# Layer 1's norms and token rows made in layer 0's feed-forward tiles, its scan interleaved with the last products, its weights loaded one slice earlier

### What is the reference?

```python
xn = layernorm(x)                                  # layer 0
s = causal_attention(xn, Wq, bq, Wk, bk, Wv, bv)   # 16 heads of 64
h = silu(fp4_linear(xn, w_gate)) * fp4_linear(xn, w_up)     # 2816 wide
x = x + s * silu(fp4_linear(h, w_down))            # fp4 of weights and activations, blocks of 16
xn = layernorm(x)                                  # layer 1
z = xn / sqrt(mean(xn * xn) + 1e-5) * norm_w
a, c, d = (sigmoid(z @ W.T) for A, C, D);  b = z @ B_w.T    # A has a bias
hs = c * scan(a, d * b)             # along the sequence: h[t] = a[t] * h[t-1] + (d * b)[t]
s = hs @ out_w.T + out_b + xn
t = xn / sqrt(mean(xn * xn) + 1e-6) * norm_weight
moe = sum over the top 2 of 8 experts of softmax weight * (gelu(t @ w1.T + b1) @ w2.T + b2)
x = x + s * silu(xn + moe)
```

### What does the change do?

Layer 1 becomes a generator that layer 0's program calls at chosen places; both share one set of small constants, and the barrier is gone. In each feed-forward tile, `mix` also takes the statistics of the new rows on VectorE and makes the norm coefficients on GpSimd; `rows` and `token_rows`, two tiles later in program order, make z and t and store them in memory. gg, st and xm have one buffer in place of two. z comes back transposed by DMA, twelve tiles while the last tile is worked on and the last four one by one. The scattered rows' zeros are written during the feed-forward. The first chunk of the scan is put ahead of the last down products. The scan's weights are loaded four tiles at a time one slice ahead and scaled between chunks. The first x tile is quantized among the attention's units. At the end ScalarE applies Silu in place of Sigmoid and a GpSimd product, VectorE makes the last addition in place of GpSimd, and the output weights are loaded in two halves before the last slice of the scan. Lines around the named operations are left out.

```diff
+    UNITS.insert(len(UNITS) - 5, ("x", 0, 0, 0))
...
+                if u + 1 < NU and UNITS[u + 1][0] == "x":
+                    x_ = row[(u + 1) % 3]
+                    after(A, k_rl[u + 1])
+                    k_xin[0] = done_by(A.activation(x_[:], x_[:], AF.Identity,
+                                                    bias=c0[:, 0:1], scale=rstd[:, 0:1]),
+                                       p.sed)
...
+                if kind == "x":
+                    k_xq[0] = k_qfree[n] = done_by(Y.dma_start_transpose(
+                        out=xqT[0][:].rearrange("p (j c) -> p j c", j=ND), in_=q[:]),
+                        p.qbo[n % 3], 16)
...
+            V.tensor_tensor(gg[:], gg[:], st[:], ALU.mult)
             V.drain()
-            k_mx[t] = done_by(V.tensor_tensor(g_, g_, xm[t % 2][:], ALU.add), p.ved)
+            k_mx[t] = done_by(V.tensor_tensor(gg[:], gg[:], xm[:], ALU.add), p.ved)
+            V.drain()
             after(Y, k_mx[t])
-            k_x1[t] = done_by(Y.dma_start(out=x1_h.ap()[t * 128:(t + 1) * 128, :], in_=g_),
-                              p.x1o[t % 2], 16)
+            k_x1[t] = given["x1", t] = done_by(Y.dma_start(
+                out=x1_h.ap()[t * 128:(t + 1) * 128, :], in_=gg[:]), p.x1o0, 16)
+            V.bn_stats(bst[:, 0:6], gg[:, 0:512])
+            V.bn_stats(bst[:, 6:12], gg[:, 512:1024])
+            V.drain()
+            k = done_by(V.bn_aggr(mv1[:, 2 * t:2 * t + 2], bst[:, 0:12]), p.ved)
+            V.drain()
+            mean, var = mv1[:, 2 * t:2 * t + 1], mv1[:, 2 * t + 1:2 * t + 2]
+            r_, c_, q_ = rstd1[:, t:t + 1], c01[:, t:t + 1], rq[:, t:t + 1]
+            one2 = [list(nn[:].ap[0]), [0, 2]]
+            after(G, k, k_kon, k_xr1.get(t - 1))
+            k = done_by(G.tensor_tensor(r_, var, kon[:, 0:1], ALU.add), p.pod)
+            after(G, k)
+            k = done_by(G.tensor_tensor(r_, r_, kon[:, 2:3], ALU.pow), p.pod)
...
+            G.tensor_tensor(cf[:, 0:2],
+                            AP(r_.tensor, r_.offset, [list(r_.ap[0]), [0, 2]]), nn[:, 2:4], ALU.mult)
+            k_cf[t] = done_by(G.tensor_tensor(cf[:, 2:4],
+                                              AP(c_.tensor, c_.offset, [list(c_.ap[0]), [0, 2]]),
+                                              nn[:, 2:4], ALU.mult), p.pod)
+            k = done_by(G.tensor_tensor(q_, nn[:, 0:1], nn[:, 2:3], ALU.mult), p.pod)
+            after(G, k)
+            given["rq"] = done_by(G.tensor_tensor(q_, q_, nn[:, 3:4], ALU.mult), p.pod)
...
+        def rows(t):
+            after(A, k_cf[t], k_zs.get(t - 1))
+            k = done_by(A.activation(zb[:], gg[:], AF.Identity, bias=cf[:, 2:3],
+                                     scale=cf[:, 0:1]), p.sed)
+            after(Y, k)
+            k_zs[t] = given["z", t] = done_by(Y.dma_start(
+                out=dram["z"].ap()[t * 128:(t + 1) * 128, :], in_=zb[:]), p.zst0, 16)
+            after(A, k_xf.get(t - 1))
+            k_xr1[t] = done_by(A.activation(xr[:], gg[:], AF.Identity, bias=cf[:, 3:4],
+                                            scale=cf[:, 1:2]), p.sed)
+            given["rows", t] = k_xr1[t]
+
+        def token_rows(t):
+            after(V, k_xr1[t], k_ts.get(t - 1))
+            if t == 0:
+                after(V, (p.nwl0, 16))
+            k_xf[t] = done_by(V.tensor_tensor(tb[:], xr[:], nw2b[:], ALU.mult), p.ved)
+            after(Y, k_xf[t])
+            k_ts[t] = given["t", t] = done_by(Y.dma_start(
+                out=dram["t"].ap()[t * 128:(t + 1) * 128, :], in_=tb[:]), p.tst0, 16)
...
+        for t in range(1, 4):
             load_xr(t)
-        norm_x(0)
-        run(quant_x(0))
         norm_x(1)
-        for t in range(NT + 1):
-            live = t < NT
-            if live:
-                gate_up(t, 0)
+        next(nxt)
+        for t in range(NT):
+            end = t == NT - 1
+            gate_up(t, 0)
             if t >= 1:
                 run(quant_h(t - 1, 2))
-            if live:
-                load_sx(t)
-                gate_up(t, 1)
-                if t + 1 < NT:
-                    run(quant_x(t + 1))
-                    norm_x(t + 2)
-                gate_up(t, 2)
-                run(quant_h(t, 0))
-            if live:
-                gate_up(t, 3)
-                g1 = quant_h(t, 1)
-                part(g1, 3.0)
+            if t >= 2:
+                rows(t - 2)
+            gate_up(t, 1)
+            given["gu", 1] = k_gu[t, 1]
+            if t >= 2:
+                token_rows(t - 2)
+            if end:
+                next(nxt)
+            if t + 1 < NT:
+                run(quant_x(t + 1))
+                norm_x(t + 2)
+            gate_up(t, 2)
+            given["gu", 2] = k_gu[t, 2]
+            if end:
+                next(nxt)
+            run(quant_h(t, 0))
+            gate_up(t, 3)
+            given["gu", 3], given["h", 3] = k_gu[t, 3], k_h[t, 3]
+            g1 = quant_h(t, 1)
+            part(g1, 3.0)
             if t >= 1:
                 down(t - 1, 0)
-            if live:
-                gate_up(t, 4)
-                run(g1)
+            gate_up(t, 4)
+            given["h", 4] = k_h[t, 4]
+            run(g1)
+            if end:
+                next(nxt)
             if t >= 1:
                 down(t - 1, 1)
-            if live:
-                gate_up(t, 5)
+            gate_up(t, 5)
             if t >= 1:
                 mix(t - 1)
+            load_sx(t)
+            if 1 <= t < (SLOTS // 128 + 3) // 4:
+                next(nxt)
+        run(quant_h(NT - 1, 2))
+        rows(NT - 2)
+        next(nxt)
+        token_rows(NT - 2)
+        down(NT - 1, 0)
+        down(NT - 1, 1)
+        given["dn"] = k_dn[NT - 1]
+        given["g"] = k_g[NT - 1, 1]
+        mix(NT - 1)
+        rows(NT - 1)
+        token_rows(NT - 1)
+        for _ in nxt:
+            pass
...
+        for r in range(0, SLOTS // 128, 4):
+            n = min(4, SLOTS // 128 - r)
+            k_fill = done_by(A.dma_start(
+                out=xs_rows[:, r:r + n, :],
+                in_=AP(zr.tensor, zr.offset, [list(zr.ap[0]), [0, n], [1, D]])), p.zfs, 16)
+            yield
...
+        k_zT = {}
+        for g in range(3):
+            after(Y, l0["z", 4 * g + 3], l0["gu", 1])
+            k_zT[g] = done_by(Y.dma_start_transpose(
+                out=zT[:].rearrange("p (j s) -> p j s", j=ND)[:, :, g * 512:(g + 1) * 512],
+                in_=z_h.ap()[g * 512:(g + 1) * 512, :]), p.zld[g], 16)
...
+        load_w(0, l0["gu", 2])
+        yield
...
+        chunk(0, 0)
+        load_w(1)
+        yield
+
+        for i in range(12, NT):
+            after(Y, l0["z", i])
+            k_zT[3] = done_by(Y.dma_start_transpose(
+                out=zT[:].rearrange("p (j s) -> p j s", j=ND)[:, :, i * 128:(i + 1) * 128],
+                in_=z_h.ap()[i * 128:(i + 1) * 128, :]), p.zld3, 16)
+        after(Y, l0["t", NT - 1], l0["x1", NT - 1])
+        k_tall = done_by(Y.dma_start(
+            out=tall[:].rearrange("p (t d) -> p t d", d=D),
+            in_=t_h.ap().rearrange("(t p) d -> p t d", p=128)), p.tal, 16)
...
+        after(G, l0["dn"])
         for i in range(4):
             load_piece()
-        stats(0)
-        for g in range(4):
-            if g < 3:
-                stats(g + 1)
-            rows(g)
-
+        for ch in range(1, 4):
+            chunk(0, ch)
+            scale_w(1, ch - 1)
+        scale_w(1, 3)
...
+        load_w(2)
+        chunk(1, 0)
+        after(V, k_lg, l0["rq"])
...
+        chunk(1, 1)
         rkp = pq[7]
-        after(T, k_m)
+        after(T, k_m, k_tri)
...
+        after(G, k_pos, k_fill, k_tall)
         for tc in range(NT):
...
+        for w in range(2):
+            scale_w(2, w)
+        for ch in range(2, 4):
+            chunk(1, ch)
+            scale_w(2, ch)
+        for nk in range(2, K0):
+            load_w(nk + 1)
             for ch in range(4):
...
+                chunk(nk, ch)
+                scale_w(nk + 1, ch)
         k_first = k_hT[(n_ch[0] - 1) % 2]
-
-
-        k_xT = {}
-
-        k_mm1 = {}
+        k_wfree = k_wm[K0, 3]
...
+                after(Y, k_mm1.get(e - 2), k_sc if e == 0 else None,
+                      k_first if e < 2 else None)
...
-            k = done_by(A.activation(gb1[r][:], g_, AF.Sigmoid), p.sed)
-            after(G, k)
-            k_gy[tc] = gb_free[tc] = done_by(G.tensor_tensor(g_, g_, gb1[r][:], ALU.mult),
-                                             p.pod)
+            k_gy[tc] = gb_free[tc] = done_by(V.scalar_tensor_tensor(
+                g_, gb1[r][:], wt2[:, tc:tc + 1], g_, ALU.mult, ALU.add), p.ved)
...
+        load_w(K0 + 1, k_oall[0])
+        after(Y, k_oall[1])
...
+                load_ow(0, [ab_free[nk]])
+                load_ow(1, [k_wm[ND - 1, 3]])
...
+            k_s = done_by(A.activation(g_, g_, AF.Silu), p.sed)
...
-            after(G, k_m, k_x2[tc])
-            k_x2f[tc] = done_by(G.tensor_tensor(ot[r][:], ot[r][:], xt2[r][:], ALU.add),
```

(140 more changed lines are left out.)

533 lines of the change are left out of this document (165 added, 368 removed).

### What did one profiled run look like?

How to read it: one execution, slowest core, us unless ns; L and a number is a source line. 1 busy time by engine, 2 the same in 40 slices (tenths; PEclk the granted TensorE clock), 3 DMA queues, 4 the chain that set the end, 5 groups by cost and what they waited for, 6 DMA issues and landing times.

```text
span 2355.0 us, 32011 instructions; the slowest of 8 cores (2294.1 to 2355.0 us)
## 1 busy us (share of the span) xinstructions
PE 1850.1 (79%) x9904; PEld 913.5 (39%) x10048; DVE 1176.5 (50%) x1653; ACT 740.8 (31%) x992; POOL 281.8 (12%) x267
## 2 busy tenths in 40 slices
PE   2599898988489999999602563799999999968868
PEld 1244444433144444444201221565555555533322
DVE  2556777778778888888424331001100011147735
ACT  1466767767411111111006111221112211123322
POOL 1200000000000000000015410000001100025524
PEclk9699999999799999999855787899999999988989
DMA  6543466547933333333295516869999999456545
GB/s 158 152 126 96 125 135 128 119 113 148 196 81 101 105 92 97 94 96 79 62 287 117 195 56 91 120 119 188 176 175 169 181 179 186 125 184 218 170 130 202
DMA packets 315749, 328.10 MB, mean 139 GB/s; under 512 B 200384, under 2 KB 249792, under 8 KB 314944
## 3 DMA queue, kind: packets, MB, share of 16 engines
q1 hardware_dynamic: 254112, 214.67, 35.5%
q0 software_dynamic: 60752, 100.81, 23.9%
q10 hardware_dynamic: 720, 10.49, 1.3%
HBM read 283.05 MB, written 70.78 MB: 150 GB/s over the span
## 4 chain that ended last, share of the span: by engine, by line
PE 49%; DMA 17%; DVE 14%; issue 6%; ACT 4%; SPq 3%; DVEq 3%; another core or an unknown queue 2%; POOL 1%; ACTq 0%; POOLq 0%
PE psum L1954 11%; PE psum L1837 7%; DMA e_ring<-w2T 7%; PE psum L707 5%; PE psum L690 5%; PE psum L498 4%; PE psum L387 4%; PE psum L1927 3%; PE psum L472 3%; PE psum L2073 3%; DMA e_xt<-x 2%; DVE a_qb L332 2%; DVE a_bm L311 2%; PE psum L410 2%; SPq L1890 2%
## 5 line engine op out<-in xcount | busy, mean ns | idle before, releaser
L690 PE MATMUL psum<-a_wgu,a_xqT 128*128 128x512 bf16 (+1 forms) x1509 | 311.7, 364 | 33.2 <-issue 27.4
L485 ACT ACTIVATE a_ex<-psum 128x1024 bf16<-128x1024 f32 (+1 forms) x320 | 282.1, 895 | 132.2 <-PE psum L478 68.9
L1927 PE MATMUL psum<-e_xTe,e_ring 128*128 128x320 bf16 x2048 | 281.7, 300 | 46.5 <-DMA e_xTe<-xs 46.2
L1964 DVE TENSOR_TENSOR e_ost<-psum,e_b2b 128x512 f32<-128x512 f32 x80 | 54.0, 690 | 527.0 <-PE psum L1954 438.9
L1954 PE MATMUL psum<-e_ring,e_hTe 128*128 128x512 bf16 x1248 | 277.9, 382 | 22.6 <-DMA e_ring<-w2T 17.0
L1927 PEld LDWEIGHTS psum<-e_xTe,e_ring 128*128 128x128 bf16 x2048 | 201.0, 98 | 127.3 <-issue 47.3
L1937 ACT ACTIVATE e_hTe<-psum,e_b1s 128x640 bf16<-128x640 f32 x128 | 101.6, 793 | 438.7 <-PE psum L1927 438.6
L690 PEld LDWEIGHTS psum<-a_wgu,a_xqT 128*128 128x128 bf16 x1536 | 151.2, 99 | 188.7 <-issue 37.4
L707 PE MATMUL psum<-a_wdT,a_hqT 128*128 128x512 bf16 x687 | 165.2, 395 | 44.7 <-DMA a_hqT<-a_qb 43.9
L1954 PEld LDWEIGHTS psum<-e_ring,e_hTe 128*128 128x128 bf16 x1280 | 125.4, 98 | 173.9 <-issue 26.8
L387 PE MATMUL psum<-a_xnT,a_wqk 128*128 128x512 bf16 x470 | 138.8, 394 | 66.1 <-DMA a_xnT<-a_xnb 64.3
(11 more groups left out here) (158 smaller groups left out, 1944.9 us busy)
## 6 DMA issues: line engine op xcount, KB each, us to landing
e_ring<-w1T POOLq DMA_DIRECT2D x32, 1024.0 KB, 34.0
e_ring<-w2T POOLq DMA_DIRECT2D x32, 1024.0 KB, 24.3
a_row<-wgu SPq DMA_DIRECT2D x44, 512.0 KB, 4.3
os<-e_ost SPq DMA_DIRECT2D x40, 512.0 KB, 5.1
e_xt<-x SPq DMA_DIRECT2D x32, 512.0 KB, 5.8
a_row<-wd_flat SPq DMA_DIRECT2D x22, 512.0 KB, 4.1
xs<-e_zero ACTq DMA_DIRECT2D x5, 2048.0 KB, 32.4
e_wfq<-wabcd_t SPq DMA_DIRECT2D x20, 512.0 KB
```

Source lines behind the costliest of these rows:

```text
L485: k_ex[n] = done_by(A.activation(pair(ex[n % 3], c, 512, 2, w), pair(pq[2 * (n % 2)], c, 512, 2, w), AF.Exp), p.sed)
L690: inst = T.matmul(pq[b + gu][:, 0:hw], xqT[t % 2][:, j * 128:(j + 1) * 128], wgu[:, o + j * hw:o + (j + 1) * hw], start=(j == 0), stop=(j ...
L1927: inst = T.matmul(pq[b + n][:, 0:HALF], wp[:, j * 512 + (hc % 4) * 128: j * 512 + (hc % 4 + 1) * 128], xTe[e % 2][:, j * CAP + n * HALF: j ...
```

### How fast was the old version?

| what | value |
|---|---|
| time, median of 3 runs | 2344.54 us (2334.28 to 2349.89) |
| profiled execution, its own time | 2356.61 us |
| its span on the slowest core (core 4) | 2355.0 us |
| spans of the 8 cores | 2294.1 to 2355.0 us |
| busy TensorE products / weight loads | 1850.1 us (79%) / 913.5 us (39%) |
| busy VectorE / ScalarE / GpSimd | 1176.5 (50%) / 740.8 (31%) / 281.8 us (12%) |
| granted TensorE clock, mean of core 4 | 0.911 |

### Did it help?

New time over old: 0.9431, so faster.

The changed kernel takes 2210.91 us (median of 4 runs, 2210.65 to 2215.12), against 2344.54 us before: the ratio is 0.9431, 95% interval 0.9395 to 0.9467, about 134 us less. The profiled execution has a span of 2209.1 us on its slowest core (core 7), with cores from 2173.2 to 2209.1 us.

What follows compares the result with a forecast made beforehand. VectorE was taken to bind the feed-forward tile, busy for 339 of 400 us. The sum 2344.5 - 134 (seam) - 40 (tail) + 48 (tiles), less a few us, gave 2215 us, 8 times in 10 between 2160 and 2275.

Steps and rivals of the forecast that it cites:

- The seam: 134 us forecast: Seam between the layers, end of layer 0's products to first expert product: 314 us would become about 180, 134 saved.
- The guess of 30 us: Seam: the last token tile's statistics, store and transposed load, priced by no row, guessed at 30 us with two chunks inside.
- the wait of about 37 us beside the scatter: Seam: the 30.81 us in which GpSimd scatters, with some 6 us beside it, was expected to stay.
- Nine chunks with logits and ranks: Seam: nine scan chunks would take 63 us, logits and ranks a guessed 8 us.
- The expert tokens' transposed load: Seam: its 43.62 us wait would stay, since the loads still wait for the scatter and the third slice.
- The tiles: 48 us forecast: Sixteen feed-forward tiles: VectorE's two statistics, one product and small operations add about 3 us each, 48 us lost.
- The rival named in the forecast: Tiles: GpSimd's norm chain stalls ScalarE and VectorE 12 us each; 240 us lost, about 2410 us; slower by over 1%: 0.03.
- The tail: 40 us forecast: Tail: TensorE idles for 73 of 292 us; just over half would come back, 40 us saved.
- The output weights' wait: Tail: this wait should end, as part of the 40 us saved; no size of its own.
- the waits for its weights: Tail: waits for the scan's weights should end, as part of the 40 us saved; no size of their own.
- The start: "a few us" forecast: Start: the first tile's quantization, moved into attention, would give a few us back.

### Why was the prediction right in its time and wrong in its parts?

The forecast was 2215 us and the kernel took 2210.9 us. The terms that made it up were less good than the sum: the cost in the tiles was forecast 24 us too small and the seam's gain 11 us too large, against gains of tail and start together some 35 us too small. That the errors cancelled was luck.

Below, the start is the time to the first gate and up product, the tiles are the sixteen feed-forward tiles, the seam runs from the last down product to the first expert product, and the tail from the last expert product to the end. Lengths of stages are means of the 8 cores of one profiled execution, unless a core is named.

**Main cause of the measured outcome.** Most of the 134 us come from what was changed along with the norms' move, not from the move. A kernel with everything else changed, but norms, rows and the scan's first chunk put back behind the tiles and a barrier, took 2226.7 us: 118 of the 134 us are there without the headline move, which is worth 16 us. Cut by stages, the seam shrank by 123 us, but the tiles grew by 72 us; with the norms put back the seam is still 39 us shorter than before, and the tiles are as long as before. The 118 us are mainly four waits: the old gate in the tail, its silu made as a Sigmoid on ScalarE and a product on GpSimd beside the scan (putting both back cost 30 to 34 us), the writing of 10 MB of zeros beside the reload at the seam (moving only that in the kernel before shortened its seam by 35 us and its time by some 20), the first tile's quantization between attention and feed-forward (22 us) and the load of the output weights before the last stage (17 us). The last two are read from the two traces and were not tried alone; the four come to some 106 us, and the rest of the 118 is not assigned. With the rows made one slice later in each tile the changed kernel took 2197.8 us, so a better place in the tile would make the move worth some 29 us.

**The seam: 134 us forecast, 141 us on core 7 (318.1 to 177.1 us), 123 in the mean.** Core 7 is the slowest of the changed kernel. The size was right, two of its pieces were not, and they cancelled. The guess of 30 us for the last token tile's way through store and transposed load was 48 us, because issuing the transposed loads takes 18 us of SyncE's queue. Of the wait of about 37 us beside the scatter, which was expected to stay, 13 us are left: the scan runs through beside the scatter, and TensorE waits only from its last scan product (1337.0 us) to the scatter's end (1349.8 us). In the kernel before a wait on "another core or an unknown queue" beside the scatter was 14 to 37 us in the chain of cores 4 to 7 and absent from that of cores 0 to 3, so the slowest core gained more than the mean. Nine chunks with logits and ranks took 76 us (71 forecast). The expert tokens' transposed load stayed, as forecast: 43.6 us before, 40.0 us after.

**The tiles: 48 us forecast, 72 measured. This is the step that failed.** The forecast took VectorE as the engine that binds the tile and added 3 us of its work to each. That holds: its added operations are two statistics at 694 and 676 ns, the aggregate at 209 ns and the product at 1224 ns, 2.8 us a tile. With the interleaving at the seam undone, so without the first chunk, the tiles still grew by 61 us; making the rows one slice later in the changed kernel gave 14 us back, which leaves 47 us, the forecast's 48. What was missing is those 14 us, VectorE waiting for ScalarE, which waited in program order for GpSimd's chain of coefficients (17.8 us of VectorE's waits in the changed kernel, 2.1 with the rows later), and some 10 us for the first scan chunk, which the forecast counted out of the seam but not into the tiles. The rival named in the forecast, a stall behind GpSimd's norm chain, is thus real, at about 0.9 us a tile and not 12.

**The tail: 40 us forecast, 58 measured.** The output weights' wait was seen rightly (19.8 to 2.7 us). For the scan the forecast named the waits for its weights, and missed the gate. The waits for the weights stand in the trace of the kernel before: at the heads of four slices TensorE waited for VectorE, which itself waited for those loads. Waits from 2063 to 2280 us on core 4 (who waited for whom: us in total, times, longest us):

```profile
PE psum L1837 <- DVE e_gbq L1844: 31.2, 4, 11.9
DVE e_wbq L1643 <- DMA e_wfq<-wabcd_t: 27.2, 7, 8.3
```

But ending them was not enough: with the old gate put back, and the weights still loaded one slice ahead, the scan's last five slices took 183.4 us, only 6 less than before (189.6) and 32 more than in the changed kernel. Scaling the weights at the head of a slice again, with the early loads kept, changed the time by 3 to 4 us. The old gate's Sigmoid made ScalarE wait in order for VectorE, and its GpSimd product made the scans longer; either alone, put back, costs 24 to 26 us of the kernel's time (23 and 19 us of it in the scan). What the new gate would have earned without the earlier loads was not tried and stays open. The gate's two costs stood in the trace of the kernel before as well, on core 7 from 2000 us (busy us, mean ns | idle before, releaser), where a scan at the seam took 1284 ns; the forecast did not use them:

```profile
L2015 ACT ACTIVATE e_gb<-e_gy 128x1024 f32<-128x1024 f32 x16 | 16.9, 1057 | 84.5 <-DVE e_gy L2012 84.5
L1862 DVE TENSOR_TENSOR_SCAN e_gbq<-e_gaq,e_gbq,e_gbq 128x512 f32<-128x512 f32 x15 | 29.5, 1967 | 7.5 <-ACT e_gaq L1854 5.7 <-issue 1.8
```

**The start: "a few us" forecast, 22 measured.** In the kernel before, the first x tile was loaded, normed, quantized and transposed between the last attention work and the first product, one after the other. Its chain of waits on core 7:

```profile
631.41 4.03 DMA a_row<-x
635.52 1.25 ACT a_row L647
636.87 1.22 DVE a_bm L311
...
643.01 3.07 DMA a_xqT<-a_qb
646.09 1.29 issue
647.38 8.76 PE psum L690 x32
```

This serial work, 16 us with TensorE idle, went into the attention's units. On core 7 the last score product of attention begins at 617.9 us before and at 614.4 after, and the gap from there to the first gate and up product went from 29.5 to 8.0 us.

### What carries over to other kernels?

Work taken out of a hole is not free where it lands: before moving it, ask which engine binds the new place, and price the move there with the in-order waits that come with it. Here, between the kernel with the norms put back behind the tiles and the changed one, 84 us of seam were exchanged for 71 us of tile. Look first at what else shares the hole (10 MB of zeros), at serial work at a stage's start, and at the engines that stand in program order behind a slower one; a Sigmoid with 17 us of ScalarE's time cost 24 us of the kernel's through the program order behind it. Where two delays meet on one engine, ending one of them earns little while the other stands: with the old gate the earlier weights were worth 6 us. And a forecast whose sum is right should still be checked by stages, since errors of opposite sign hide each other.

### What did the runs show of the hardware?

A VectorE scan of 128 x 512, 1284 ns alone, took 2497 ns in the mean when GpSimd multiplied two 1024-wide rows beside it, and a GpSimd product that took 2.35 us took 3.18 us when it began while VectorE was multiplying rows. The Trainium skill, "SBUF — State Buffer", section "Who interferes with whom", says that only the port pair shared by VectorE and GpSimd causes contention, and that it is an exclusive lock. VectorE's and GpSimd's timelines of the kernel before, on core 7, agree in the main:

```profile
2098.74 2.15 DVE L1862 TENSOR_TENSOR_SCAN e_gbq<-e_gaq,e_gbq,e_gbq 128x512 f32<-128x512 f32 x1 [0.16 <-issue]
2104.20 2.35 DVE L1643 TENSOR_TENSOR e_wbq<-e_wfq,e_nwa 128x1024 bf16<-128x1024 f32 x2
```

```profile
2097.45 2.35 POOL L2017 TENSOR_TENSOR e_gy<-e_gy,e_gb 128x1024 f32<-128x1024 f32 x1 [30.81 <-ACT e_gb L2015]
2105.58 3.18 POOL L2017 TENSOR_TENSOR e_gy<-e_gy,e_gb 128x1024 f32<-128x1024 f32 x1 [1.78 <-ACT e_gb L2015]
```

The first product ends at 2099.80 us, 1.06 us after the scan began, and the scan takes 0.87 us longer than alone. VectorE's two products end at 2106.55 us, 0.97 us after GpSimd's second product began, and that one takes 0.83 us longer. Each time the operation that began first kept its time, and the other lost most of the overlap.

The reload of x1 waited 47.9 us beside the writing of zeros and 23.7 us without it, on different issuing queues (SyncE and ScalarE). The Trainium skill, "DMA: Bandwidth & Descriptors", section "Queues, rings and completion order", says that each DMA engine goes round between the queues that have work. The turns themselves are in no row here; what the trace shows fits them, a DMA share of 1.02 between 1180 and 1260 us before and of 0.74 in the same time with the zeros moved (core 7).

While GpSimd scattered rows in the kernel before, ScalarE on core 4 stood for 30.9 us on something that the profile calls another core or an unknown queue, and VectorE for 8.0 us; ScalarE went on 3.6 us after the last scatter instruction. In the chains that ended last, such a wait stands beside the scatter on cores 4 to 7 before and, shorter, on cores 1 to 3 after (up to 22.5 us). What it waited for was not tried and stays open.
